# Dense products of a graph network: sets of transposed blocks with TensorE two sets ahead

### What does this kernel compute?

```python
return agg @ Wl + x @ Wr + b                                     # GraphSAGE, three times
xl = x @ W_l + b_l;  xr = x @ W_r + b_r                          # GATv2
h0 = x @ W + b                                                   # APPNP, once, before its ten steps
a_src_n = jnp.einsum('nhc,hc->nh', xw, att_src)                  # GAT; a_dst_n likewise
proj = gat_out @ Wp + bp                                         # GAT, its end
```

### Which lines change?

A call works on sets of blocks: four, or two where each block is transposed twice, so six sets of four and one of one, or twelve of two and one of one. The transposes of a set stand side by side in one PSUM tile, one ScalarE instruction copies them (125 x 4 = 500 columns), and one VectorE addition, with the bias broadcast over the blocks, empties a PSUM tile that holds the products of the set (two additions where the output has two parts). TensorE transposes the first two sets ahead of any product, and then set n + 2 before the products of set n. The transposed tiles and the copies have three buffers, and the product tiles two. The number of transposes and products, their sizes and their types are the same.

```diff
@@ -820,49 +820,68 @@
 
 
     NW = len(weights)
+    B = 4 // NW
+    sets = [range(c, min(c + B, CH)) for c in range(0, CH, B)]
     with Stage(nc, name) as st:
-        turned = [st.ps(f"turned{k}", [K, 512], F32) for k in range(2)]
+        turned = [st.ps(f"turned{k}", [K, 512], F32) for k in range(3)]
         prod = [st.ps(f"prod{k}", [LO, 512], F32) for k in range(2)]
-        lhs = [st.sb(f"lhs{k}", [K, NW * P], F32) for k in range(2)]
+        lhs = [st.sb(f"lhs{k}", [K, B * NW * LO], F32) for k in range(3)]
         transposed, copied = st.sem("transposed"), st.sem("copied")
         multiplied, added = st.sem("multiplied"), st.sem("added")
         with nc.Block() as block:
             @block.tensor
             def _(pe):
-                for c in range(CH):
-                    if c >= 2:
-                        pe.wait_ge(copied, c - 1)
-                    for w in range(NW):
-                        mm = pe.transpose(turned[c % 2][:, w * P:w * P + LO], rows[:, c, w * K:(w + 1) * K],
-                                          g.ident[0:LO, 0:LO])
+                def turn(n):
+                    if n >= 3:
+                        pe.wait_ge(copied, n - 2)
+                    for j, c in enumerate(sets[n]):
+                        for w in range(NW):
+                            at = (j * NW + w) * LO
+                            mm = pe.transpose(turned[n % 3][:, at:at + LO], rows[:, c, w * K:(w + 1) * K],
+                                              g.ident[0:LO, 0:LO])
                     mm.then_inc(transposed, 1)
-                    if c >= 2:
-                        pe.wait_ge(added, c - 1)
-                    pe.wait_ge(copied, c + 1)
-                    for w in range(NW):
-                        mm = pe.matmul(prod[c % 2][:, 0:M], lhs[c % 2][:, w * P:w * P + LO], weights[w],
-                                       start=(w == 0), stop=(w == NW - 1))
+
+                for n in range(2):
+                    turn(n)
+                for n in range(len(sets)):
+                    if n + 2 < len(sets):
+                        turn(n + 2)
+                    if n >= 2:
+                        pe.wait_ge(added, n - 1)
+                    pe.wait_ge(copied, n + 1)
+                    for j in range(len(sets[n])):
+                        for w in range(NW):
+                            at = (j * NW + w) * LO
+                            mm = pe.matmul(prod[n % 2][:, j * M:(j + 1) * M], lhs[n % 3][:, at:at + LO], weights[w],
+                                           start=(w == 0), stop=(w == NW - 1))
                     mm.then_inc(multiplied, 1)
 
             @block.scalar
             def _(act):
-                for c in range(CH):
-                    act.wait_ge(transposed, c + 1)
-                    if c >= 2:
-                        act.wait_ge(multiplied, c - 1)
-                    act.activation(lhs[c % 2][:, :].rearrange("k (w p) -> k w p", w=NW)[:, :, 0:LO],
-                                   turned[c % 2][:, 0:NW * P].rearrange("k (w p) -> k w p", w=NW)[:, :, 0:LO],
-                                   ACT.Copy).then_inc(copied, 1)
+                for n in range(len(sets)):
+                    act.wait_ge(transposed, n + 1)
+                    if n >= 3:
+                        act.wait_ge(multiplied, n - 2)
+                    cols = len(sets[n]) * NW * LO
+                    act.activation(lhs[n % 3][:, 0:cols], turned[n % 3][:, 0:cols], ACT.Copy).then_inc(copied, 1)
 
             @block.vector
             def _(v):
-                for c in range(CH):
-                    v.wait_ge(multiplied, c + 1)
+                for n in range(len(sets)):
+                    b, c = len(sets[n]), slice(sets[n][0], sets[n][-1] + 1)
+                    v.wait_ge(multiplied, n + 1)
                     if parts == 1:
-                        v.tensor_tensor(out[:, c, :], prod[c % 2][:, 0:M], bias, ALU.add).then_inc(added, 1)
+                        v.tensor_tensor(out[:, c, :], prod[n % 2][:, 0:b * M].rearrange("p (c f) -> p c f", c=b),
+                                        bias.rearrange("p (a f) -> p a f", a=1).to_broadcast([LO, b, M]), ALU.add
+                                        ).then_inc(added, 1)
                     else:
-                        v.tensor_tensor(out[:, c, :, :], prod[c % 2][:, 0:M].rearrange("p (k f) -> p k f", k=parts),
-                                        bias.rearrange("p (k f) -> p k f", k=parts), ALU.add).then_inc(added, 1)
+                        for k in range(parts):
+                            f = slice(k * (M // parts), (k + 1) * (M // parts))
+                            whole = prod[n % 2][:, 0:b * M].rearrange("p (c f) -> p c f", c=b)
+                            done = v.tensor_tensor(out[:, c, k, :], whole[:, :, f],
+                                                   bias[:, f].rearrange("p (a f) -> p a f", a=1)
+                                                   .to_broadcast([LO, b, M // parts]), ALU.add)
+                        done.then_inc(added, 1)
 
 
 def norm_relu(nc, g, name, x, out):
```

### What did one profiled run look like?

The page is one execution under the profiler, slowest core; times in us unless marked ns, Lnnn a source line. Parts: engine busy times, 40 slices in busy tenths (PEclk is TensorE's granted clock), DMA queues, the critical chain, the costliest instruction groups (busy, mean ns, idle before and its releaser), DMA issues. The chain is left out here.

```text
span 8438.5 us, 164833 instructions
## 1 busy us (share of the span) xinstructions
PE 6186.3 (73%) x41195; PEld 4199.5 (50%) x41196; DVE 4958.4 (59%) x14100; ACT 2675.2 (32%) x5863; POOL 1320.4 (16%) x1232
## 2 busy tenths in 40 slices
PE   1454554277767577666997799588888999899996
PEld 1333333144446355422775699466663333377774
DVE  6555555455542566666113344455558999877775
ACT  2100000144450366600775000366660000144442
POOL 0677777100000233300000000000000000000000
PEclk9999999755567799988998899677778999999997
DMA  1000000100020122200333200111110000011110
GB/s 69 2 3 3 3 3 3 39 3 3 3 94 1 38 72 73 71 6 11 92 94 91 64 2 2 52 57 57 56 58 5 2 3 2 18 56 55 56 55 25
DMA packets 258955, 295.49 MB, mean 35 GB/s; under 512 B 53887, under 2 KB 250871, under 8 KB 257072
## 3 DMA queue, kind: packets, MB, share of 16 engines
q1 hardware_dynamic: 231308, 285.63, 11.1%
q0 software_dynamic: 27520, 8.06, 1.5%
HBM read 159.65 MB, written 132.97 MB: 35 GB/s over the span
## 5 line engine op out<-in xcount | busy, mean ns | idle before, releaser
L1346 DVE TENSOR_REDUCE gat_max_group_top<-gat_max_ps_m 125x1 f32<-125x512 f32 x1880 | 1186.8, 681 | 121.6 <-PE gat_max_ps_m L1320 107.8
L501 POOL DMA_INDIRECT slots<-place_stage,place_stage_i x825 | 984.0, 1193 | 359.9 <-issue 357.3
L1318 PE MATMUL gat_max_ps_m<-gat_max_marks,g_axis 128*125 128x512 bf16 x1880 | 819.7, 436 | 125.7 <-DVE gat_max_group_top L1346 83.8
L1076 ACT ACTIVATE gat_score_hot<-gat_score_ps_apart 125x512 bf16<-125x512 f32 x1504 | 815.0, 598 | 276.2 <-PE gat_score_ps_apart L1069 275.8
L1785 PE MATMUL gat_sum_ps_y<-gat_sum_y,gat_sum_oh 128*125 128x260 f32 x3008 | 746.8, 391 | 55.9 <-issue 54.6
L1318 PEld LDWEIGHTS gat_max_ps_m<-gat_max_marks,g_axis 128*125 128x125 bf16 x1880 | 251.3, 134 | 925.7 <-DVE gat_max_group_top L1346 923.3
L1862 DVE TENSOR_TENSOR gat_sum_y<-gat_sum_z,gat_sum_y 128x256 f32<-128x256 f32 x1504 | 568.7, 419 | 232.0 <-ACT gat_sum_y L1828 232.0
L764 DVE TENSOR_TENSOR first_counts<-first_counts,build_blk 125x125 f32 x1504 | 430.2, 286 | 340.7 <-PE build_blk L732 136.7
L1069 PE MATMUL gat_score_ps_apart<-gat_score_marks,g_axis 128*125 128x512 bf16 x1504 | 582.8, 463 | 43.6 <-DMA gat_score_marks<-marks 38.0
L1785 PEld LDWEIGHTS gat_sum_ps_y<-gat_sum_y,gat_sum_oh 128*125 128x125 f32 x3008 | 535.2, 188 | 155.8 <-issue 82.5
L1004 PE MATMUL prop_acc<-prop_parts,second_counts 125*125 125x192 bf16 x6250 | 531.1, 249 | 68.3 <-DMA second_counts<-countsd 46.1
(11 more groups left out here) (400 smaller groups left out, 10824.1 us busy)
## 6 DMA issues: line engine op xcount, KB each, us to landing
stash_h<-gat_score_z SPq DMA_DIRECT2D x376, 136.0 KB, 1.7
gat_sum_z<-stash_h SPq DMA_DIRECT2D x376, 136.0 KB, 2.1
stash<-gat_score_z SPq DMA_DIRECT2D x376, 132.0 KB, 1.7
gat_sum_z<-stash SPq DMA_DIRECT2D x376, 132.0 KB, 2.1
countsd<-first_counts SPq DMA_DIRECT2D x1, 17089.8 KB
second_counts<-countsd SPq DMA_DIRECT2D x1, 17089.8 KB
slots<-place_stage,place_stage_i POOLq DMA_INDIRECT x825, 2.6
sort_attrs<-in_edge_attr_dram SPq DMA_DIRECT2D x1, 6445.3 KB
```

The lines of the kernel that those rows point to most:

```text
L501: pool.indirect_dma_start(out=rows, out_offset=bass.IndirectOffsetOnAxis(stage_i[:, half, t:t + 1], 0), in_=stage[:, half, t, :], in_offse ...
L1076: act.activation(self.hot[s][k % HOT][:, :], self.ps[s][:, :], ACT.Relu).then_inc(self.ready, 1)
L1318: pe.matmul(bank[:, :], g.axis[:, 1, 1, :], marks.group(k // GH, k % GH), start=True, stop=False)
L1346: v.tensor_reduce(group_top[b][:, h:h + 1], ps_m[(k * H + h) % 8][:, :], AX_X, ALU.max).then_inc(reduced, 1)
```

### How long did it take before?

| | before |
|---|---|
| time, median of 3 runs | 8443.48 us (8443.07 to 8444.65) |
| the profiled execution | 8440.3 us, span 8438.5 us |
| mean granted TensorE clock | 0.868 |
| PE / PEld / DVE / ACT / POOL busy | 73 / 50 / 59 / 32 / 16% |

### What happened to the run time?

The kernel now needs 1.6% less time.

The changed kernel takes 8310.6 us (median of 4 runs, 8304.43 to 8317.52) against 8444.06 us for the kernel before (8443.07 to 8446.1). The ratio is 0.9842, 95% interval 0.9825 to 0.9859: about 133 us less. The runs of the changed kernel lie 13 us apart, those of the kernel before 3 us. The profiled execution took 8305.96 us (span 8304.2 us).

The account below looks back on a forecast made before the run. TensorE's wait for the ScalarE round trip was taken to bound the dense calls. Gains of 67 (GraphSAGE) + 28 (GATv2) + 23 (attention terms) + 33 (projection) = 151 us, a little less for overlap, gave 8300 us, range 8280 to 8345.

Parts of the forecast that it names:

- The main cause: In the seven dense calls TensorE waits for the round trip through the ScalarE copy; the change removes it, keeping all records.
- the forecast's 0.214 us: Dense calls at clock 0.50: time per TensorE record; 75 records make 16 us, plus about 1.5 us filling and draining.
- this part of the gain at 103 us: Six calls at clock 0.50: GraphSAGE 33.2 to 17.5 three times, GATv2 39.1 to 18, attention 34 to 17.5, projection 51.7 to 33.5.
- The clock rises in each call: New dense calls: clock rises from 0.50 to 1.00 after 3 us, making calls about 11 us and the projection 19.
- the 151 us of the sum: Gain of the calls with the clock's rise: GraphSAGE 67, GATv2 28, attention terms 23, projection 33 us.
- imperfect overlap: Reason given for taking a little off the summed gain, for a point of 8300 us.
- The price at full clock: Dense calls after the clock's rise to 1.00: 0.107 us a record, against 0.214 before it.
- The absorbed call: APPNP call gives nothing: the propagation behind it waits 46.1 us for the counts' load, and a shorter call lengthens that.
- The rival: Long edge stages: denser bursts lower their clock, 1.5% eats up the gain, 8450 us; no own chance, slower overall 0.01.

### Why was the prediction right in the sum and wrong about the clock?

The forecast was 8300 us with a range of 8280 to 8345, and 8310.6 us was measured (8304.43 to 8317.52).

- **The main cause holds.** Before, TensorE transposed a block, waited for ScalarE's copy of it, multiplied, and only then went on: in the projection call a block took 2.05 us, of which its six records, at the forecast's 0.214 us each, needed 1.3. With transposes ordered two sets ahead this wait is gone, and the calls on the path fell from 223.1 to 86.7 us in all, 136.4 us of a span that fell by 134.3. Order alone, with sets of a single block, took 8334.8 us and so brought 109 us; sets alone, with no transposes ahead, brought 66 us, as each set still showed an idle time of 0.77 us. The two add up to more than 133 us, as both remove the same wait.
- **Removing the wait needs no clock.** The forecast priced a record at 0.214 us at the lower level (1.2 GHz) and had this part of the gain at 103 us. In calls that stayed there the price was near that with 64 rows: the attention terms went from 33.8 to 17.0 us, with 17.5 forecast. With 128 rows it was 0.19 to 0.20: a GraphSAGE call wholly at 0.50 in another profile took 15.5 us with 17.5 forecast, and the projection, with the order alone changed and wholly at 0.50, 29.4 with 33.5. By these lengths and GATv2's 18.5 us the part is some 112 us, an estimate.
- **"The clock rises in each call" failed.** The prediction took from one stretch of the kernel before, where the clock reached 1.00 some 3 us after TensorE had begun to work without a gap, that it would do so in each call. In the changed kernel's profile it rose in three of seven calls: 4.4 us after the start in the first of GraphSAGE, 3.6 us in GATv2's and 5.1 us in the projection. The second and third GraphSAGE calls began at 1.00, fell after 1.4 and 1.2 us and stayed at 0.50 for some 13 us in which PE was busy throughout; they took 14.4 us, where about 11 were forecast. The attention terms stayed at 0.50 for all of their 17 us, where 11 were forecast. These three calls gave 18.4, 18.7 and 16.8 us, with 22.3, 22.3 and 23 forecast: 13.7 us short, nearly all of the difference between the 151 us of the sum and the 136.4 us that the calls gave. The fall in two of them came from the stop of TensorE ahead of the call: with 17 unused transposes put there, which left stops of 1.19 and 0.30 us in place of one of 3.5 us, the clock stayed at 1.00 and each took 8.3 us. Why it never rose in the attention terms stays open.
- **That the number came close was in part luck.** The clock was to give 48 us and gave some 25, the wait 103 and gave some 112, and the two errors have opposite signs. The 8 us taken off the sum for imperfect overlap helped too; overlap was not the reason, as PE is busy all through these calls.
- **Which call rises is not the same in every execution.** In a second profile of the same kernel the first GraphSAGE call stayed at 0.50 and took 15.5 us against 10.4. The Trainium skill, "TensorE: Matmul & The Clock Gate", Part 1 (The HAM clock gate), says that the monitor behind the gate runs free of the program, so that one kernel can show different numbers of slow matmuls in different executions. The two profiles agree with that. The same part of the Trainium skill says that activity releases the throttle; the attention terms, busy for 17 us at 0.50, differ from it, and here the measurement decides.
- **The price at full clock** was 0.107 us a record. With 128 rows it was right (0.104 in the projection, which took 18.4 us with 19 forecast). With 64 rows each change between transposes and products costs more, even with sets of four: in GATv2's call the twelve records of a set took 1.61 us at full clock, 0.134 us each.
- **The absorbed call.** That the APPNP call would give nothing was right: the call lost 18.6 us, and the wait for the load of the counts behind it went from 46.1 to 65.4 us, as the load is issued ahead of the call and its data are used 98.8 us (before) and 99.9 us (after) later. With the new code in that call alone the kernel took 8447.9 us against 8443.7, a ratio of 1.0005 (0.9995 to 1.0015).
- **The rival**, denser bursts lowering the clock of the edge stages, did not come: the mean granted clock from the attention terms' end to the projection was 0.90 in both profiles, over 3019 us in both, and over 1800 us behind GATv2's call 0.92 before and 0.93 after. It was also priced too high: 1.5% of these 4819 us is 72 us, which would not have eaten up the gain and does not lead to the 8450 us that the forecast gave it.

### What carries over to other kernels?

Where one engine alternates with another on small blocks, first change the order so that it produces the next blocks ahead of using the last ones; here that alone gave four fifths of the gain. Larger sets gave the rest, about half of it by fewer changes between transposes and products and about half by a clock that happened to stand higher. Before counting a shorter stage, look at what the next stage waits for last: a load issued ahead takes the gain of the whole stage. A clock that may rise in short bursts belongs into the range and not into the point, one burst at a time; keeping TensorE at work across the gap before a burst that follows a dense stage is what held it up here, in two calls of one profile.

### What did the runs show of the hardware that was not expected?

- PE busy without a gap does not mean a full clock: 17 us at 0.50 in the attention terms (64 rows, 8 columns out) and in the APPNP call (64 rows, 64 columns out), in all three profiles that have both in sets of four and with transposes ahead; in the GATv2 call (64 rows, 128 columns out) the clock rose in two of these three and the call took 12.1 and 11.8 us, against 18.5 in the third. Why was not tested.
- A stop of TensorE of 3.5 us at 1.00 was followed by a fall 1.4 and 1.2 us into the next burst, in the second and third GraphSAGE calls, and the clock stayed down to their end. With the stop cut to 1.19 and 0.30 us there was no fall, and the burst took 8.3 us in place of 14.4. With sets of one block and the same stop the clock fell after 1.1 us and was back at 1.00 4.5 us after the start, in both calls; why it came back there and not with sets of four was not tested.
- A change between a 125-row transpose and a 64-row product cost 0.35 us from start to start at 0.50, and the change back 0.34 us, where two like records inside a set stand 0.21 us apart; with 128-row products the weight load started 0.21 us ahead and six records took 1.15 us. What in the engine makes the difference was not tried.
